# Clustered attention in a twelve-sublayer decoder: patch choice from gathered keyframe tokens, unrolled batch steps, and values with channels on partitions

## What was changed

`clustered_attention` has one block now, with all 16 batches written out.

- The patch choice gathers the 16 keyframe tokens of each batch with a matmul against `koh`, projects all 256 of them at once to q and k, multiplies, and sums the heads with a matmul against `headmask`.
- The gather reads `m.X` itself, not a copy made by GpSimd. Queries and chosen tokens come from one matmul of 256 columns, up to seven batches ahead.
- q, k and v are projected for groups of four batches.
- The probabilities are divided by their sum on GpSimd before the transposes.
- The value product has `V4` as the stationary side and four strips of 32 channels in one bank, so its result has channels on partitions and goes straight into the output projection; the scatter back comes last, for four batches at once, with the bias added there by a one-row matmul.
- In step b the engines work on scores of b, transposes of b-2, values of b-3, output of b-4.

```diff
-                with pool.Fori(0, TURNS) as t:
-                    for l in range(LANES):
-                        pool.tensor_copy(xb[:, l, :], m.XT[:, LANES * t + l, :]).then_inc(copied.sem, 1)
...
-                        nc.tensor.matmul(m.bank(l, 0)[:, 0:256], xb[:, l, :], w[:, 0:256], start=True, stop=True).then_inc(made.sem, 1)
...
+                def choose():
+                    pe.wait_ge(key_hot.sem, key_hot.at(0))
+                    for b in range(NB):
+                        last = mm(m.PS[:, 0, 16 * b:16 * b + 16], m.X[:, b, :], koh[:], start=True, stop=True)
+                    last.then_inc(keys_in.sem, 1)
+                    mm(m.PS[0:1, 5, 0:D], bcol[:, 2:3], wo[:], start=True, stop=True).then_inc(const_made.sem, 1)
...
+                    mm(m.PS[:, 1, 0:256], w[:, 0:128], xk[:], start=True, stop=True)
+                    mm(m.PS[:, 2, 0:256], w[:, 128:256], xk[:], start=True, stop=True).then_inc(proto.sem, 1)
...
+                def gather_tokens(b):
...
+                    mm(m.PS[:, gather_bank(b), 0:256], m.X[:, b, :],
+                       gather[:].rearrange("p a c -> p (a c)"), start=True, stop=True).then_inc(gathered.sem, 1)
...
+                def score(b):
+                    pe.wait_ge(kexp_ready.sem, kexp_ready.at(0, b))
...
+                    mm(m.PS[:, b % 2, :], qT[:, b // G % 2, b % G, :], kexp[:, b % 2].rearrange("p h s -> p (h s)"),
+                       start=True, stop=False)
+                    mm(m.PS[:, b % 2, :], m.ident16[:], shut16[:].rearrange("p h s -> p (h s)"), start=False,
+                       stop=True).then_inc(scores.sem, 1)
...
-                        for j in range(4):
-                            last = mm(m.bank(l, 2)[:, 32 * j:32 * j + 32], PT[:, l, 128 * j:128 * j + 128],
-                                      V4[:, l, 32 * j:32 * j + 32], start=True, stop=True)
...
+                def values(b):
...
+                    for j in range(4):
+                        last = mm(m.PS[32 * j:32 * j + 32, 6, 128 * (b % 2):128 * (b % 2) + 128],
+                                  V4[:, b // G % 2, b % G, 32 * j:32 * j + 32], PT[:, b % 2, j, :], start=True, stop=True)
...
+                def spread_back(g):
...
+                    mm(m.PS[:, 5, :], gqT[:], yq[:].rearrange("p a c -> p (a c)"), start=True, stop=False)
+                    mm(m.PS[:, 5, :], m.ones[0:1, :], const[:].rearrange("o a c -> o (a c)"), start=False,
+                       stop=True).then_inc(y_ready.sem, 1)
...
+                for b in range(AHEAD):
+                    gather_tokens(b)
+                    if b == G - 1:
+                        project_q(0)
+                project_k(0)
+                project_v(0)
+                for b in range(NB + 5):
+                    if b < NB:
+                        score(b)
+                    if 2 <= b < NB + 2:
+                        turn(b - 2)
...
             @block.scalar
...
+                for b in range(NB + 5):
+                    if 2 <= b < NB + 2:
+                        move_probs(b - 2)
+                    if b + AHEAD < NB:
+                        move_tokens(b + AHEAD)
...
+                    if 3 <= b < NB + 3:
+                        move_values(b - 3)
+                    if b < NB:
+                        exponential(b)
...
+            @block.gpsimd
...
+                def divide(b):
+                    pool.wait_ge(shared.sem, shared.at(0, b))
+                    pool.tensor_tensor(P[:, b % 3], P[:, b % 3], share[:, b % 2, :].unsqueeze(2).to_broadcast([128, NH, 32]),
+                                       ALU.mult).then_inc(divided.sem, 1)
+
+                expand(0)
+                expand(1)
+                for b in range(1, NB + 1):
+                    divide(b - 1)
+                    if b + 1 < NB:
+                        expand(b + 1)
...
             @block.vector
...
+                for b in range(NB + 5):
+                    if 1 <= b < NB + 1:
+                        shares(b - 1)
+                    if b < NB:
+                        centre(b)
+                    if b % G == 3 and b // G + 1 < GROUPS:
+                        take_v(b // G + 1)
+                    if b % G == 0 and b >= 2 * G:
+                        add(b // G - 2)
```

More of the change, by code:

```diff
@@ L1111, in clustered_attention @@
     K4, FC, NP = 4, 8, 4
+    G = 4
+    GROUPS = NB // G
+    AHEAD = 7
     scale = 8 ** -0.5
@@ L1122, in clustered_attention @@
[L1122 to L1127, removed]
@@ L1161, in clustered_attention @@
[L1161 to L1169, removed]
@@ L1170, in clustered_attention @@
[L1170 to L1223, removed]
@@ L1224, in clustered_attention @@
-        (copied, gathered, g_moved, q_made, v_made, q_ready, k_ready, v_ready, kexp_ready, scores, centred, exped,
-         turned, moved, pv, o_ready, o_made, o_moved, y_ready, added) = (m.named(n, LANES) for n in names)
-        with nc.Block() as block:
-            @block.gpsimd
-            def _(pool):
-                with pool.Fori(0, TURNS) as t:
-                    for l in range(LANES):
-                        pool.wait_ge(gathered.sem, gathered.before(t))
-                        pool.tensor_copy(xb[:, l, :], m.X[:, LANES * t + l, :]).then_inc(copied.sem, 1)
-                    for l in range(LANES):
-                        pool.wait_ge(k_ready.sem, k_ready.at(t, l))
-                        pool.tensor_tensor(kexp[:, l].rearrange("p (h s) -> p h s", h=NH),
-                                           kT[:, l, :].unsqueeze(1).to_broadcast([128, NH, 32]),
-                                           m.headmask[:].unsqueeze(2).to_broadcast([128, NH, 32]), ALU.mult).then_inc(kexp_ready.sem, 1)
+        shut, vmask, mean16 = sb("shut", [128, 32]), sb("vmask", [128, 128]), sb("mean16", [128, 16])
@@ new lines, in clustered_attention @@
+        xk, qk, prod = sb("xk", [128, NB * 16]), sb("qk", [128, NB * 16]), sb("prod", [128, NB * 16])
+        best, meanb = sb("best", [128, 2]), sb("meanb", [128, 2, 128])
+        top, first = sb("top", [128, K4, NP]), sb("first", [128, K4, NP])
+        chosen, most = sb("chosen", [128, K4]), sb("most", [128, K4])
+        tid = sb("tid", [128, 32])
+        gather, gqT = sb("gather", [128, 2, 128]), sb("gqT", [128, 128])
+        shut16, const = sb("shut16", [128, NH, 32], BF16), sb("const", [1, G, D])
@@ new lines, in clustered_attention @@
+        xg = sb("xg", [128, 2, G, 2, 128])
+        qT, kT, V4 = sb("qT", [128, 2, G, 128]), sb("kT", [128, 2, G, 32]), sb("V4", [128, 2, G, 128])
+        kexp, P, PT = sb("kexp", [128, 2, NH, 32]), sb("P", [128, 3, NH, 32]), sb("PT", [128, 2, 4, 128])
+        OT, yq = sb("OT", [128, 2, 128]), sb("yq", [128, G, D])
+        peak, total, share = sb("peak", [128, NH]), sb("total", [128, NH]), sb("share", [128, 2, NH])
+        key_hot, keys_in, keys_moved, proto, proto_q, products, heads_made, meaned, spread = (
+            m.named(n) for n in ("score_ready", "dist_made", "dist_clipped", "projected", "qk_unit", "dist_rooted", "gate_up",
+                                 "row_sum", "score_spread"))
@@ new lines, in clustered_attention @@
+        query_hot, gq_turned, picked, shut_ready, const_made = (
+            m.named(n) for n in ("silued", "gq_turned", "chosen", "hidden", "rel_made"))
+        gathered, g_moved, kexp_ready, scores, centred, exped = (
+            m.named(n, NB) for n in ("gathered", "gathered_moved", "kexp_ready", "scores", "centred", "exped"))
+        shared, divided, turned, moved, pv, o_moved, o_made = (
+            m.named(n, NB) for n in ("scaled", "row_done", "probs_turned", "probs_moved", "pv", "o_moved", "o_made"))
@@ L1239, in _, with gather_bank @@
+        q_made, q_ready, k_made, k_ready, v_made, v_ready, stored, y_ready, added = (
+            m.named(n, GROUPS) for n in ("q_made", "q_ready", "kv_made", "k_ready", "v_made", "v_ready", "stored", "y_ready",
+                                         "added"))
+        def gather_bank(b):
+            return 1 + b % G if b < AHEAD else G
+        with nc.Block() as block:
             @block.tensor
@@ new lines, in choose @@
+                def choose():
[4 more added lines that the diff above has]
+                    mm(m.PS[0:1, 5, 0:D], bcol[:, 2:3], wo[:], start=True, stop=True).then_inc(const_made.sem, 1)
+                    pe.wait_ge(query_hot.sem, query_hot.at(0))
+                    nc.tensor.transpose(m.PS[:, 6, 0:128], gather[:, 0, :], m.ident[:]).then_inc(gq_turned.sem, 1)
+                    pe.wait_ge(keys_moved.sem, keys_moved.at(0))
+                    mm(m.PS[:, 1, 0:256], w[:, 0:128], xk[:], start=True, stop=True)
+                    mm(m.PS[:, 2, 0:256], w[:, 128:256], xk[:], start=True, stop=True).then_inc(proto.sem, 1)
+                    pe.wait_ge(products.sem, products.at(0))
+                    for h in range(2):
+                        last = mm(m.PS[:, 3, 16 * h:16 * h + 16], prod[:, 128 * h:128 * h + 128], m.headmask[:],
```

(188 more changed lines are left out.)

164 lines of the change are left out of this document (57 added, 107 removed).

## The computation

```python
def _L1_attn_ref(x, W_qkv, b_qkv, W_proj, b_proj, clusters, keyframes):
    # here: 16 heads of 8 channels, 4 clusters of 8 frames, 4 patches in a frame, 32 frames = 128 tokens a batch
    q, k, v = [... for i in range(3)]                  # x @ W_qkv + b_qkv, [B, H, S, P, D]
    q_proto, k_proto = q[:, :, keyframes], k[:, :, keyframes]
    attn_score = jnp.mean(jnp.max(jnp.sum(k_proto * q_proto, axis=-1), axis=1), axis=0)
    _, patch_idx = jax.lax.top_k(attn_score, tk)       # the best patch of each cluster, over all batches
    for ci in range(K):
        q_local = q[:, :, clusters[ci]]                # every query of this cluster
        # keys and values: the chosen patch of clusters 0 and ci in full, of the others in 5 of 8 frames
        ...
        out_local = _attn(q_local, k_local, v_local, scale)
        out_frames = out_frames.at[:, :, frame_ids].add(out_local)
    return out @ W_proj + b_proj
```

## The kernel as it stood

| | us |
|---|---|
| time, median of 3 runs | 2096.54 (2093.59 to 2098.45) |
| the profiled execution's own time | 2096.19 |
| its span in the profile | 2094.1 |
| TensorE busy in the span | 1547.6 (74%) |
| VectorE busy | 1284.6 (61%) |
| ScalarE busy | 791.5 (38%) |
| GpSimd busy | 396.9 (19%) |
| mean granted TensorE clock | 0.853 |

### Profiler output for the unedited kernel

One profiled execution on the slowest core, in us unless ns is written; L12 is line 12 of the kernel. 1 busy time (PEld: TensorE's weight loads), 2 busy tenths in 40 slices (PEclk: granted clock), 3 DMA queues, 4 the chain that ended last, 5 costly groups with the idle time before them and its releaser, 6 DMA issues. The chain is left out here.

```text
span 2094.1 us, 35839 instructions
## 1 busy us (share of the span) xinstructions
PE 1547.6 (74%) x13223; PEld 1137.5 (54%) x13223; DVE 1284.6 (61%) x2990; ACT 791.5 (38%) x1758; POOL 396.9 (19%) x512
## 2 busy tenths in 40 slices
PE   4894425885998979999689997999999889400016
PEld 2573324673665568778578885566666557300014
DVE  2785576655895845555466664654433379687763
ACT  2782011333664235555355554442222268200003
POOL 1531001214320012443422221000000133100020
PEclk9897555877999989999899997999999889755558
DMA  2000000000000010000010003000000000122101
GB/s 66 2 3 10 0 3 13 0 0 21 2 2 32 1 60 2 2 2 2 1 42 1 2 2 122 1 1 1 0 1 1 18 2 2 47 40 35 33 8 32
DMA packets 29771, 32.01 MB, mean 15 GB/s; under 512 B 5343, under 2 KB 25007, under 8 KB 28975
## 3 DMA queue, kind: packets, MB, share of 16 engines
q1 hardware_dynamic: 29615, 29.91, 5.1%
HBM read 25.71 MB, written 4.19 MB: 14 GB/s over the span
## 5 line engine op out<-in xcount | busy, mean ns | idle before, releaser
L1508 DVE TENSOR_TENSOR sub_hid<-sub_act_g,psum 128x512 f32<-128x512 f32 x160 | 109.6, 686 | 174.4 <-ACT sub_act_g L1486 173.5
L1486 ACT ACTIVATE sub_act_g<-psum 128x512 f32<-128x512 f32 x160 | 95.2, 597 | 296.3 <-PE psum L1451 296.2
L1461 PEld LDWEIGHTS psum<-sub_experts_d,sub_hid 128*128 128x128 f32 x1280 | 165.4, 191 | 75.7 <-issue 61.7
L1461 PE MATMUL psum<-sub_experts_d,sub_hid 128*128 128x128 f32 x1280 | 170.7, 277 | 5.6 <-DVE sub_hid L1508 5.3
L1450 PE MATMUL psum<-all_XT,sub_experts_g 128*128 128x512 f32 x320 | 167.0, 604 | 1.8 <-DVE sub_hid L1508 1.8
L1451 PE MATMUL psum<-all_XT,sub_experts_u 128*128 128x512 f32 x320 | 164.9, 597 | 0.0
L2070 PE MATMUL psum<-all_ident,sub_count 16*128 16x16 f32 x1 | 0.3, 285 | 208.7 <-DVEq L2149 208.7
L236 POOL TENSOR_SCALAR all_X<-all_X,sub_norm_st 128x128 f32<-128x128 f32 x44 | 23.1, 537 | 618.3 <-DVE sub_norm_st L219 618.3
L241 ACT ACT_TABLE_LOAD x12 | 15.4, 1283 | 307.9 <-PEq L2005 227.1
L429 PE MATMUL psum<-all_ident,sub_P 128*128 128x128 f32 x768 | 109.6, 288 | 7.2 <-ACT sub_PT L535 3.6
L2070 PEld LDWEIGHTS psum<-all_ident,sub_count 16*128 16x128 f32 x1 | 0.2, 178 | 209.5 <-DVEq L2149 209.5
(11 more groups left out here) (471 smaller groups left out, 3798.6 us busy)
## 6 DMA issues: line engine op xcount, KB each, us to landing
sub_experts_g<-in_f_g SPq DMA_DIRECT2D x1, 2048.0 KB, 9.4
sub_experts_u<-in_f_u SPq DMA_DIRECT2D x1, 2048.0 KB, 13.8
sub_experts_d<-in_f_d SPq DMA_DIRECT2D x1, 2048.0 KB, 17.2
dist_scratch<-sub_dist SPq DMA_DIRECT2D x4, 256.0 KB, 2.8
sub_dist_rows<-dist_scratch SPq DMA_DIRECT2D x8, 128.0 KB, 3.4
costs_scratch<-sub_cost_rows SPq DMA_DIRECT2D x8, 128.0 KB, 3.0
sub_here<-costs_scratch SPq DMA_DIRECT2D x8, 128.0 KB, 3.9
sub_gates<-gate_scratch SPq DMA_DIRECT2D x8, 128.0 KB, 2.7
```

The costliest lines, as they stand in the source:

```text
L1461: last = mm(m.PS[:, 4 + e % 2, j * 128:(j + 1) * 128], hid[:, e % 2, c, j * 128:(j + 1) * 128], wd[:, chunks * e + c, :], start=(c == 0), ...
L1486: act.activation(act_g[:, n % 2, :], m.PS[:, 2 * (n % 2), :], ACT.Silu).then_inc(silued.sem, 1)
L1508: dve.tensor_tensor(hid[:, e % 2, u % chunks, :], act_g[:, n % 2, :], m.PS[:, 2 * (n % 2) + 1, :], ALU.mult).then_inc(freed.sem, 1)
```

## Expected

The prediction took TensorE to set the changed sublayer's steady pace: 16 (choice) + 8 (filling) + 67 (16 batches) + 9 (drain) = 100 us instead of 150, 50 us less, so 2046 us, range 2028 to 2066 us.

## On the chip

The kernel now needs 2.7% less time.

| | before | after |
|---|---|---|
| time, median, us | 2095.07 (2093.32 to 2098.45, 4 runs) | 2039.28 (2038.16 to 2041.06, 4 runs) |
| ratio of the times | | 0.9733, interval 0.9716 to 0.9749 |
| span of the profiled execution, us | 2094.1 | 2038.3 |
| the sublayer, from one layer norm's table load to the next | 158.5 | 104.2 |
| of it: patch choice | 32.2 | 17.1 |

The kernel is 55.8 us faster, and 54.3 of them lie in the changed sublayer. The next sublayer took 166.4 us instead of 170.9; all others together took 3.0 us more. Two executions, one of the kernel before (6039.63 us) and one of the experiment with the value product alone (2584.02 us), took far longer than the rest, and the ratios leave them out.

The account below looks back on a forecast made before the run.

Parts of the forecast that it names:

- The patch choice: Start of the changed sublayer: projecting 256 gathered columns once instead of 16 batches takes 16 us in all, before 32 us.
- The weight-bound gathers of the keyframe tokens: In the patch choice: 32 weight-bound matmul instructions at 0.18 us each, 5.8 us.
- Filling: Ahead of the steady batches: seven gathers and first projections fill the pipeline, adding 8 us.
- The drain: Behind the last batches: a drain of four steps, the store and the residual add, 9 us.
- The steady part: The 16 batches in the filled pipeline: TensorE sets the pace at 4.2 us a batch, 67 us for 16.
- The price of TensorE's work: Steady batches: about 1950 f32 columns a batch, 512 costing 1.09 us; 4.7 us with mask and transposes.
- one of the forecast's prices: TensorE work of a steady batch: 3.9 us if the four 32-channel strips of the value product overlap.
- The way to a slower kernel: Changed sublayer: waits hold the clock at 0.5, a batch costs 7.5 us, kernel 2106 us; slower given 0.04.
- GpSimd's two passes a batch: Steady batches: two GpSimd passes of 512 could slow VectorE; a batch then costs some 5 us, kernel still faster than before.
- the old turn: Eight turns of two batches before: 14.7 us each, no engine full, each stage waiting for the one before it.

## Afterwards

### Why the prediction was right in its time, and wrong about what sets the pace

The forecast was 2046 us (2028 to 2066); 2039.28 us were measured.

- The patch choice was forecast at 16 us instead of 32. It takes 17.1 us, and with the new choice alone in the kernel before, the sublayer lost 16.8 us (158.5 to 141.7), 2.0 of them in the eight turns (117.7 to 115.7). The weight-bound gathers of the keyframe tokens, forecast at 5.8 us, took 7.0 us (32 instructions at half clock, granted clock 0.50).
- Filling (8 us) took 8.3 us. The drain (9 us) took 10 us, counted from one step behind the last scores to 415.9 us.
- The steady part was forecast at 4.2 us a batch, set by TensorE, whose work was put at 3.9 to 4.7 us a batch; GpSimd's order was given no wait. This step failed. The pace is 3.82 us, and TensorE does not set it: its work is 47.4 us in 57.3, 3.2 us a batch, at a granted clock of 1.00 (the 2.4 GHz level) all through. It waits 9.9 us for expanded keys, since GpSimd does the division of the last batch ahead of the next expansion. With a third key buffer and the expansion one batch further ahead, the pace fell to 3.30 us a batch, and TensorE was busy 46.5 of 50.0 us. Too much work for TensorE and no wait for GpSimd partly cancelled, so that 4.2 came near 3.82 is luck.
- The price of TensorE's work was not what was wrong. From the first gather with the chosen patches to the last statistics it was busy 65.5 us, 4.1 us a batch. But 7.4 us of that ran in the filling and 10.8 us in the drain, and the forecast counted filling and drain beside 16 full batches.
- The four channel strips of the value product do overlap, as one of the forecast's prices assumed: their eight instructions, 512 moving columns in all, take 0.43 us, where 512 columns of the scores take 1.1 us at the same clock. The operands the other way round take 0.98 us. The overlap of strips is what the Trainium skill says on the page "TensorEngine Tiling (Array Packing)", section "Key Properties": tiles work independently, in weight loads and matmuls alike. The traces agree, with these 0.43 us.
- The sum was 100 us; 17.1 + 8.3 + 61.1 + 10 is 96.5. The term that was mis-sized is the steady one: 67 us against 61.1.
- The way to a slower kernel was a clock held at half for the whole stretch. It stayed at 1.00. But what the forecast feared is real in a nearby kernel: with each batch finished before the next one starts, the granted clock was 0.66 to 0.69, a batch took 10.2 us, and the kernel 2137.9 us, 43 us slower than before.
- GpSimd's two passes a batch did not slow VectorE: its passes over 512 elements take 0.63 to 0.69 us as before. In the kernel before, one VectorE product with both inputs in SBUF (the masking of the values, L1308, 128x128) did take 0.77 us against 0.29 us for one of the same size with an input in PSUM (L1306), with GpSimd at its expansions in the same stretch; the product of queries and keys in the old choice (L1156, 128x128, both inputs in SBUF), with GpSimd idle, took 0.29 us. The batches of the changed kernel have no VectorE product of 128 or 512 elements with both inputs in SBUF. By the Trainium skill, page "SBUF — State Buffer", section "Who interferes with whom", it is VectorE instructions with two SBUF inputs that contend with a GpSimd instruction that reads SBUF. These three times fit; no run changes GpSimd's part alone.

The main cause of the measured outcome is the skew of the steps, that is the overlap of different batches; the second is the patch choice. With the changed kernel's instructions in turns of two batches, the order of the kernel before, the time was 2086.9 us, 47.7 us over the changed kernel, and a turn took 14.29 us against 14.28 before. Over the sublayer, in one profile of each kernel: 158.5 us before, 16.8 off with the new choice alone, 8.0 on with the new forms in the old order as well (149.7 against 141.7), 45.5 off with the skew: 104.2 us. These shares hold for parts added in this sequence; in the skewed order the new form of the value product was worth 6.6 us of the sublayer (110.8 against 104.2), and no run skews the old forms as a whole. The new forms lose 8 us without skew although the value product alone saves 13.8 in the old loop. One reason is argued from the waits: the division on GpSimd now stands between row sum and transposes, and in turns of two the transposes' weight loads wait 27.4 us for it in seven turns, 3.9 us a turn; before, they waited 21.8 us for the exponential in eight turns, 2.7 us a turn. No run takes the division away alone.

What stays open is how much of the skew's 45 us needs the clock. From the first scores to the last statistics, turns of two took 117.4 us at a granted clock of 0.73, and the skewed order took 71.1 us at 0.99. Of these 46.3 us, 21.5 are time in which TensorE no longer stands idle (34.5 to 13.0), and 24.8 are busy time of the same instructions (83.0 to 58.1). The order set both off, since the instructions are the same; but no run held the clock up in the old order, so what the overlap would give at an unchanged clock is not known. The prediction took the old turn for a chain in which no engine is full; TensorE was busy for 98.9 of the 117.7 us of the eight turns, and idle for 18.8 us.

### What to carry to other kernels

When a loop's steps follow one another through three or four engines, look at the interval from one batch to the next and at the work of the busiest engine in it: the difference is what a skew of the steps can give while the work costs what it did. Here that was 18.8 us in the eight turns before, with TensorE the busiest, and the skew gave more, as the work then ran at a higher granted clock. A new form gives what it takes off the chain: the value product alone gave 13.8 us in the old order. Work that is moved to another engine (here the division) can lengthen the chain, and should be tried in the order in which it will run. Once the steps are skewed, the order of two instructions on a helper engine can set the pace.

### What the runs showed of the hardware that was not expected

- The busy share of TensorE does not tell the granted clock. Before, TensorE was busy 84% of the eight turns and was granted 0.76 on average; after, 83% of the steady part and 1.00. A busy time is longer at the low clock, so the shares hide unequal busy time: 98.9 us against 65.5 over the 16 batches.
- The next sublayer, whose code did not change, took 166.4 us after the changed kernel, 170.9 us before, and 173.6 us with the expansion further ahead. From 45 to 80 us behind its start the granted clock was 1.00, 0.88 and 0.88. Each is one profile. The unchanged code ahead of the changed sublayer also varied: in the profiled executions of the two kernels and the six experiments it ended between 311.96 and 316.27 us. So a difference of some 4 us in an unchanged stage is no proof that the change caused it.
